# One stream of row tasks per engine for a recurrent attention, a retention and two FFNs on one core

**Trace summary.** How to read it: one execution, slowest core, us unless ns; L and a number is a source line. 1 busy time by engine, 2 the same in 40 slices (tenths; PEclk the granted TensorE clock), 3 DMA queues, 4 the chain that set the end, 5 groups by cost and what they waited for, 6 DMA issues and landing times.

```text
span 879.7 us, 9067 instructions
## 1 busy us (share of the span) xinstructions
PE 784.9 (89%) x3026; PEld 429.4 (49%) x3026; DVE 619.7 (70%) x991; ACT 301.2 (34%) x553; POOL 475.6 (54%) x609
## 2 busy tenths in 40 slices
PE   3979989798989999566788899999999999999987
PEld 2334333233333333112367676667657765866576
DVE  3568999989999999998478735544553554256574
ACT  3442234152415122302557133402521242143364
POOL 3556778768774976554257225613541463166363
PEclk9999999999999999957899799999999999999999
DMA  9202000000000000000053000000000000000013
GB/s 318 91 5 90 1 0 1 0 1 1 0 1 0 1 0 1 0 1 1 0 204 125 14 1 1 2 0 1 1 1 1 0 1 1 1 1 1 0 66 126
DMA packets 10273, 23.29 MB, mean 26 GB/s; under 512 B 2930, under 2 KB 3954, under 8 KB 9204
## 3 DMA queue, kind: packets, MB, share of 16 engines
q1 hardware_dynamic: 10228, 22.72, 7.2%
HBM read 18.53 MB, written 4.19 MB: 26 GB/s over the span
## 4 chain that ended last, share of the span: by engine, by line
PE 52%; DVE 22%; issue 9%; POOL 8%; ACT 5%; SPq 2%; DMA 1%; DVEq 0%; POOLq 0%; ACTq 0%
DVE St L1174 8%; PE bank L486 6%; PE bank L531 6%; PE bank L487 6%; PE bank L488 6%; DVE bank L1070 5%; PE bank L773 5%; POOL AT L1434 3%; DVE xm L1073 3%; PE bank L750 3%; PE bank L595 2%; PE bank L683 2%; PE bank L684 2%; PE bank L763 2%; PE bank L501 2%
## 5 line engine op out<-in xcount | busy, mean ns | idle before, releaser
L1434 POOL TENSOR_TENSOR St<-St,rT 128x512 f32<-128x512 f32 x128 | 157.8, 1235 | 101.9 <-DVE St L1174 101.9
L1174 DVE TENSOR_TENSOR_SCAN St<-dT,bank 128x512 f32<-128x512 f32 x128 | 155.3, 1213 | 1.9
L1434 POOL TENSOR_TENSOR AT<-AT,c_causal 128x128 f32<-128x128 f32 x128 | 62.4, 518 | 117.4 <-ACT AT L800 116.5
L1434 POOL TENSOR_TENSOR xm<-xm,xnT 128x512 f32<-128x512 f32 x80 | 96.9, 1224 | 23.2 <-DVE xm L1073 23.2
L1070 DVE TENSOR_TENSOR bank<-bank,kT 128x512 f32<-128x512 f32 x128 | 86.3, 674 | 0.0
L800 ACT ACTIVATE AT<-bank,c_shrink 128x512 f32<-128x512 f32 (+3 forms) x128 | 55.3, 543 | 83.9 <-PE bank L750 83.9
L557 PE MATMUL bank<-loT,sel_row 128*128 128x512 f32 x96 | 52.8, 592 | 34.8 <-DVE St L1174 34.8
L1070 DVE TENSOR_TENSOR x<-bank,x 128x512 f32<-128x512 f32 x64 | 43.3, 684 | 39.1 <-PE bank L684 15.2
L1380 DVE TENSOR_SCALAR retT<-retT,gc 128x512 f32<-128x512 f32 x16 | 17.2, 1078 | 67.1 <-POOL gc L1434 67.1
L1073 DVE SCALAR_TENSOR_TENSOR xm<-bank,vecs,delta 128x512 f32<-128x512 f32 x80 | 55.6, 742 | 9.1 <-PE bank L501 9.0
L1434 POOL TENSOR_TENSOR loT<-AT,hiT 128x512 fp32r<-128x512 f32 x32 | 44.6, 1398 | 30.4 <-ACT hiT L800 30.4
(11 more groups left out here) (163 smaller groups left out, 1684.2 us busy)
## 6 DMA issues: line engine op xcount, KB each, us to landing
out<-x SPq DMA_DIRECT2D x4, 1024.0 KB, 4.3
x<-x_in SPq DMA_DIRECT2D x1, 2048.0 KB, 9.1
w_wx<-w_in_wx SPq DMA_DIRECT2D x1, 1280.0 KB, 8.1
x<-x_in SPq DMA_DIRECT2D x2, 512.0 KB, 3.9
x<-x_in SPq DMA_DIRECT2D x1, 1024.0 KB, 7.6
x<-w_in_wq SPq DMA_DIRECT2D x1, 1024.0 KB, 9.5
mish<-w_in_q_b SPq DMA_DIRECT2D x1, 1024.0 KB, 5.0
retT<-w_in_k_b SPq DMA_DIRECT2D x1, 1024.0 KB, 4.9
```

Source lines behind the costliest of these rows:

```text
L1174: nc.vector.tensor_tensor_scan(St[:, m % RING, 1:T + 1], dT[:, turn_of(i, m // DV), :], vb.bank(("vb", m, i))[:], 0.0, ALU.mult, ALU.add)\
L1434: nc.gpsimd.tensor_tensor(dst, a, b, op).then_inc(sig.sem, 1)
```

**Old kernel.**

| what | value |
|---|---|
| median of three runs | 881.91 us (880.55 to 881.96) |
| profiled execution: time, span | 881.59 us, 879.7 us |
| TensorE busy | 784.9 us (89%), 3026 matmul records |
| VectorE busy | 619.7 us (70%) |
| GpSimd, ScalarE busy | 475.6 us, 301.2 us |
| scan instructions | 128, of which none before 60 us and none after 420 us |
| first retention product (L486) on the chain of waits | 497.4 us |
| TensorE busy in 60 us: 540 to 600, 640 to 700, 700 to 760, 760 to 820 us | 59.6, 59.6, 59.6, 59.5 us |
| TensorE busy in 820 to 830, 830 to 840, 870 to 880 us | 9.5, 7.3, 4.2 us |
| granted TensorE clock, whole span | 0.961 of full speed |

**Computes.**

```python
x = x + attn_a(layernorm(x))      # x is (4, 512, 512)
x = x + ffn(layernorm(x))         # ffn: layernorm, then a ternary weight and a bias
x = x + attn_b(layernorm(x))
x = x + ffn(layernorm(x))         # the same weights

# attn_a: 16 heads of 16; r, k, v, w (decay), g from token-shifted mixes of x
def step(S, inp):                 # over the 512 tokens
    rt, kt, vt, dt = inp
    kv = kt[..., :, None] * vt[..., None, :]
    ot = einsum('bhk,bhkv->bhv', rt, S + bonus * kv)
    S = dt[..., None] * S + kv
    return S, ot
# then a norm per head, the gate g * sigmoid(g), and Wo

# attn_b: 8 heads of 64; rotated q and k
scores = einsum('bhid,bhjd->bhij', q, k) * decay      # causal
ret = einsum('bhij,bhjd->bhid', scores, v)
ret = (ret - mean) / sqrt(var + EPS) * gn_weight + gn_bias   # over a whole head
out = mish(x @ wg.T) * y @ wo.T
```

**Modification.** The stages disappear as program order. Each engine gets one list of tasks over all rows and all four blocks, written out in an order that was computed from summed durations of the tasks. The FFN of a row runs inside the neighbouring stages: rows 0 and 1 of the first FFN among the scans of row 3, row 2 after the last scan, row 3 inside the first retention row; rows 0 to 2 of the second FFN inside the retention of the rows behind them. PSUM is divided into two rings for the whole program: four banks (`front`) for everything that is projected, transposed or summed, and four (`late`) that belong to spreads and the scan's sums first and to scores, retention and head norms later. Further edits: values are no longer split, so that the spread is plain FP32 with 64 contraction rows; the two low-rank products of decay and gate write 64 rows each of one bank; the gate uses one Silu; layer norms' normalisation is all on ScalarE; the retention's weights are split in eight halves by ScalarE and GpSimd, loaded after the scan's last projections; the decay table of the retention comes one pair at a time.

```diff
-ORDER = (MK, MV, MW, MR, MG)
+ORDER = (MK, MV, MW, MG, MR)
+STRIP = (0, 2, 1, 3)
...
+        norms = [(NA, 0), (NA, 1), (NA, 2), (NA, 3), (NF1, 0), (NF1, 1), (NF1, 2), (NB, 0),
+                 (NF1, 3), (NB, 1), (NF2, 0), (NB, 2), (NF2, 1), (NB, 3), (NF2, 2), (NF2, 3)]
...
         vb = Order(psum[3:6])
         front = Order([psum[n] for n in (6, 0, 1, 2)])
-        scan_sum = psum[7]
...
+        late = Order(psum[3:6] + [scan_sum], after_scan)
...
-            def spread(m, i):
...
-                nc.tensor.matmul(dst[:], sel_row[:, dv % 8, :], vS(i, hf, dv // 8), start=True, stop=True).then_inc(vb_psum.sem, 1)
...
+            def spread(m, i):
+                hf, dv = m // DV, 4 * STRIP[m % 4] + m // 4 % 4
+                rows = (LO, UP)[dv // 8]
+                dst = vb.open(pe, ("vb", m, i), state_ready, i, m + 1)
...
+                nc.tensor.matmul(dst[:], CA["sel_row"][rows, dv % 8, :], vT[turn_of(i, hf)][rows, :], start=True, stop=True)\
+                    .then_inc(vb_psum.sem, 1)
...
+            def project_low(i, chunks):
...
+                    for j in range(2):
+                        s = 2 + j
+                        pe.wait_ge(xm_ready.sem, xm_ready.at(i, s * CC + c + 1))
+                        mm = nc.tensor.matmul(dst[(LO, UP)[j], :], WA["ab_a"][:, c, j * R:(j + 1) * R], xm[s % 3][:, c, :],
+                                              start=(c == 0), stop=(c == CC - 1))
...
+            unit_transposes(NF1, 0, 0, 0); unit_transposes(NF1, 0, 1, 0); spread(5, 3); spread(6, 3); center(1, 2); bonus(0, 3)
+            spread(7, 3); head_sums(0, 3); spread(8, 3); unit_product(NF1, 0, 0); unit_product(NF1, 1, 0)
+            unit_transposes(NF1, 1, 0, 0); spread(9, 3); unit_transposes(NF1, 1, 1, 0); spread(10, 3); spread(11, 3)
...
+            center(1, 3); variance(1, 3); unit_product(NF1, 2, 1); unit_product(NF1, 3, 1); unit_transposes(NF1, 0, 0, 2)
+            project_out(0, 3); unit_transposes(NF1, 0, 1, 2); project_out(1, 3); project_out(2, 3); project_out(3, 3)
+            unit_product(NF1, 0, 2); unit_product(NF1, 1, 2); unit_transposes(NF1, 1, 0, 2); unit_transposes(NF1, 1, 1, 2)
+            transpose_b(0, 0); transpose_b(1, 0); transpose_b(2, 0); transpose_b(3, 0); unit_product(NF1, 2, 2)
+            unit_product(NF1, 3, 2); qk(0, 0, 0); qk(0, 1, 0); project_v(0, 0); project_v(1, 0); project_v(2, 0); scores(0, 0, 0)
...
+            project_out_b(1, 3, 3); project_out_b(2, 3, 3); project_out_b(3, 2, 3); project_out_b(3, 3, 3)
+            unit_product(NF2, 2, 2); unit_product(NF2, 3, 2); unit_transposes(NF2, 0, 0, 3); unit_transposes(NF2, 0, 1, 3)
+            unit_transposes(NF2, 1, 0, 3); unit_transposes(NF2, 1, 1, 3); unit_product(NF2, 0, 3); unit_product(NF2, 1, 3)
+            unit_product(NF2, 2, 3); unit_product(NF2, 3, 3)
...
+                activation(sg[i % 2][:, hf, :], front.bank(("lowb", 1, hf, i))[:], ACT.Silu, sg_ready, bias=V["bg"][:, hf:hf + 1])
...
+            def weight_hi(m):
...
+                nc.scalar.activation(WB[n][0][:, cs, :], raw[:], ACT.Copy).then_inc(b_hi, 1)
...
-            def v_low(hf, i):
...
-            def gate(hf, i):
...
+            def grow(p, i):
...
+                tensor_tensor(retT[:, p, :], late.bank(("ret", p, i))[:], grow_of[:, p % 2, :], ALU.mult, ret_ready)
...
+            kv_product(15, 2); mix(2, 1, 3); kv_product(16, 2); scan(14, 2); scan(15, 2); mix(2, 2, 3); kv_product(17, 2)
+            mix(2, 3, 3); scan(16, 2); kv_product(18, 2); mix(3, 0, 3); mix(3, 1, 3); scan(17, 2); bonus_times_v(0, 2)
...
+            def weight_lo(m):
...
+                nc.gpsimd.tensor_tensor(WB[n][1][:, cs, :], raw[:], WB[n][0][:, cs, :].bitcast(F32), ALU.subtract).then_inc(b_lo, 1)
```

More of the change, by code:

```diff
@@ L41, with __init__, at @@
 class Signal:
-    def __init__(self, ctx, nc, name, per, started):
+    def __init__(self, ctx, nc, name, per):
         self.sem = ctx.enter_context(nc.semaphore(name))
         self.per = per
[L48 to L57, removed]
-        return i * self.per + k
[L61 to L89, removed]
+    def at(self, i, k):
+        assert i >= 0 and 1 <= k <= self.per, (i, k, self.per)
+        return i * self.per + k
 class Order:
-    def __init__(self, banks):
-        self.banks, self.groups, self.place = banks, [], {}
+    def __init__(self, banks, held=()):
+        self.banks, self.groups, self.place = banks, list(held), {}
     def bank(self, key):
@@ L251, in hybrid_block, with split_of, unit_before @@
         F_lo = {n: signal(s + "_lo", 4) for n, s in ((NF1, "f1"), (NF2, "f2"))}
+        units = [(norm, i, u) for norm in (NF1, NF2) for i in range(B) for u in range(2)]
+        def split_of(norm, i, u):
+            return (hiT, loT) if (norm, i, u) == units[-1] else (f_hi, f_lo)
+        def unit_before(norm, i, u):
+            n = units.index((norm, i, u)) - 1
+            return units[n] if n >= 0 else None
         xn_ready = signal("xn_ready", CC)
@@ L326, in hybrid_block, with half_weight @@
         lr_no = {MK: 2, MV: 4, MR: 6, MW: 8, MG: 10}
[L328 to L349, removed]
         def sc_no(p, jt, e):
             return 2 * (p * TT + jt) + e + 1
[L354 to L373, removed]
         wmean = St[:, 1, 1:P + 1]
-        wq_raw, sel_raw = x[:, 3 * TT:4 * TT, :], x[:, 2 * TT:2 * TT + 2, :]
+        wq_raw = x[:, 3 * TT:4 * TT, :]
         bias_raw, two_raw = St[0:2, 0, 1:T + 1], kT[0][:, 0, 0:P]
-        n_loads = len(CA) + 10
+        n_loads = len(CA) + 6
+        b_consts = ("shrink", "causal", "pair_mean")
+        b_loads = len(b_consts) + 2
+        def half_weight(m):
+            return ("q_b", "k_b", "v_b", "g_b")[m // 2], slice(m % 2 * 2, m % 2 * 2 + 2)
         block = ctx.enter_context(nc.Block())
@@ new lines, in _ @@
+            load(wq_raw, weights["wq"], wq_loaded)
+            load(x[:, 2 * TT:3 * TT, :], rows_of(x_in, 2), x_loaded[2])
+            sp.wait_ge(wq_ready, 1)
+            load(x[:, 3 * TT:, :], rows_of(x_in, 3), x_loaded[3])
+            sp.wait_ge(proj_psum.sem, proj_psum.at(B - 1, 8))
+            sp.wait_ge(lowb_psum.sem, lowb_psum.at(B - 1, 4))
+            for m in range(8):
+                n, cs = half_weight(m)
+                if m:
+                    sp.wait_ge(b_lo, m)
+                load(raw[:], weights[n][:, cs, :], raw_loaded)
+                sp.wait_ge(raw_loaded, 16 * (m + 1))
@@ new lines, in _, with grow_pair @@
+            sp.wait_ge(NA.out_psum.sem, NA.out_psum.at(B - 1, TT))
+            sp.wait_ge(state_ready.sem, state_ready.at(B - 1, N_STEPS))
+            for n in ("cos", "sin"):
+                load(CB[n][:], consts[n], rot_loaded)
+            for n in b_consts:
+                load(CB[n][:], consts[n], b_loaded)
+            load(grow_of[:], consts["grow"][:, 0:2, :], b_loaded)
+            load(wo_b[:], weights["o_b"], b_loaded)
+            def grow_pair(p, i):
+                pair = i * PAIRS + p
+                sp.wait_ge(ret_ready.sem, pair - 1)
+                sp.dma_start(grow_of[:, p % 2, :], consts["grow"][:, p, :]).then_inc(grow_loaded[p % 2], 16)
@@ new lines, in store @@
+            def store(i, tiles):
+                sp.wait_ge(NF2.x_added.sem, NF2.x_added.at(i, tiles.stop))
+                sp.dma_start(rows_of(out, i)[:, tiles, :], x[:, i * TT + tiles.start:i * TT + tiles.stop, :]).then_inc(x_stored, 16)
+            for i in range(B):
+                for p in range(PAIRS):
+                    if i or p >= 2:
+                        grow_pair(p, i)
+                if i:
+                    store(i - 1, slice(0, TT))
+            store(B - 1, slice(0, 2))
@@ new lines, in mix @@
+            def mix(s, k, i):
+                n = ORDER[s]
+                dst = [front.open(pe, ("mus", s, c, i), dm_ready, i, s * CC + c + 1) for c in (2 * k, 2 * k + 1)]
+                if i == 0:
+                    pe.wait_ge(wx2_loaded, 16)
+                pe.wait_ge(lr_ready.sem, lr_ready.at(i, lr_no[n]))
+                for e in range(2):
+                    c, rows = 2 * k + e, (LO, UP)[e]
+                    nc.tensor.matmul(dst[e][:], WA["wx2"][rows, n, c * P:(c + 1) * P], lr[rows, n, :], start=True, stop=True)\
+                        .then_inc(mus_psum.sem, 1)
@@ new lines, in project @@
+            def project(s, hf, i, chunks):
+                n = ORDER[s]
+                key = ("proj", n, hf, i)
+                reader, k = (rk_ready, hf + 1) if n == MR else (proj_ready, ready_no[n, hf])
+                dst = front.open(pe, key, reader, i, k) if 0 in chunks else front.bank(key)
+                if i == 0:
+                    pe.wait_ge(*((loaded, 16 * n_loads) if n == MR else (wkv_loaded, 32)))
+                for c in chunks:
+                    pe.wait_ge(xm_ready.sem, xm_ready.at(i, s * CC + c + 1))
+                    w = WA[{MR: "wr", MK: "wk", MV: "wv"}[n]][:, c, hf * P:(hf + 1) * P]
+                    mm = nc.tensor.matmul(dst[:], w, xm[s % 3][:, c, :], start=(c == 0), stop=(c == CC - 1))
```

(215 more changed lines are left out.)

1466 lines of the change are left out of this document (575 added, 891 removed).

**Forecast.** VectorE was taken to bound the scans (end near 416 us), TensorE the retention: start near 448 us, 330 us plus four FFN rows at 10 us plus 5 us waits to 823 us, last row 22 us: 845 us, range 818 to 870.

**Effect.** Change in run time: -1.6%.

The kernel after takes 867.38 us (median of four runs, 867.13 to 867.73), the kernel before 881.93 us beside it. The ratio is 0.9838, with a 95% interval from 0.9821 to 0.9855: faster by 14.5 us, where 37 us were forecast. The gain is clear of the noise but only 1.6%; with a line at 2% the two kernels count as equally fast, an outcome to which the prediction gave a chance of 0.02.

The account below looks back on a forecast made before the run.

Parts of the forecast that it names:

- the risks: Scan stage: FP32 spreads that never overlap add 80 us to TensorE and make it the limit; slower had chance 0.11.
- the sum: Whole kernel: scans end near 416 us, retention starts near 448 us and ends at 823 us, last FFN row to 845 us.
- the other side: Whole kernel: TensorE limits the scan, the retention's rings stall, time ends near 895 us; slower had chance 0.11.
- its 895 us: Whole kernel: end time if spreads never overlap, costing TensorE 80 us, with stalls from two four-bank rings in the retention.
- 4 us a row saved: Scan stage, VectorE: loses the value split (four of 0.69 us a row) and a gate product, about 4 us a row.
- 13 us for the first FFN's statistics and sums: Scan stage, VectorE: two FFN rows add sixteen operations of some 0.68 us, or 13 us with the small ones.
- 25 us to close the fourth row: After the last scan: output projection and its sums close row 3 some 25 us later, FFN row 2 running meanwhile.
- An FFN row of 52 products and transposes: FFN on TensorE: a row of 36 products and 16 transposes costs about 10 us wherever it lies.
- The 45 us of the forecast: Retention: growth over its 330 us, from four FFN rows at 10 us plus 5 us of new waits.
- the 5 us of new waits: Retention: extra waiting of 5 us, added to 330 us and four FFN rows, ending at 823 us.
- the two rings of four banks: Retention: stalls from two four-bank PSUM rings were part of the slower case ending near 895 us.
- forecast 22 us: End of the kernel: the last FFN row alone adds about 22 us, from 823 to 845 us.

**Why the prediction had the direction but the wrong limit in the scan stage.**

**The main cause.** The change moves one product of every scan step, the spread, from FP32R (in the kernel before it took v as a high and a low FP32R part) to plain FP32, and that makes TensorE the limit of the scan stage, where VectorE had been. It costs 43 us, and this is the main reason why the kernel took 867.38 us where 845 us were forecast. With this product alone put back to FP32R the changed kernel took 824.07 us instead of 867.38 us; with this product put into the kernel before, and the value split gone with it, that one took 924.97 us instead of 881.24 us. With 64 us of work taken from VectorE's scans instead, the changed kernel took 861.38 us, only 6 us less, so VectorE was no longer the limit. The granted clock does not explain the cost either: up to the last scan it was 0.95 of full speed before and 0.98 after. The rest of the change is worth 57 us (881.24 to 824.07 us), and some 14 us are what is left of it. One reservation: the kernel with 824.07 us rounds v and has no value split. The split cost VectorE 16 operations of 0.69 us, 11 us, and VectorE is 96% busy in the scan stage of that kernel (309.3 of 320.6 us), so a kernel that keeps it would, as an estimate from these rows, end up to 11 us later; it was not tried.

**The step that failed: the spread stood among the risks and not in the sum.** The prediction described the FP32 spread rightly (two records of 0.45 us in place of one, TensorE becoming the limit), but only as the way in which the time ends on the other side, with 80 us and a chance of one in ten; how 80 us make the 50 us from 845 to its 895 us was not worked out. The sum itself carried the spread at 0 us, without a reason, and left VectorE as the limit. In the kernel before, TensorE was busy for 299 of the 349 us from 70 to 419 us, so there were 50 us to take up and not 80 us; a cost of that size could not vanish, and part of it belonged in the likeliest case. Measured, a lone spread holds TensorE for 1.05 us where its FP32R form holds it for 0.42 us; 0.63 us in 128 steps would be 80 us as forecast. Put into the order of the kernel before, the spread did add 82.5 us of busy time. In the changed kernel, where neighbouring spreads from opposite halves of the partitions overlap (1.06 us for two), it added 53.2 us (350.5 to 403.8 us up to the end of the last scan); 12.4 us of that went into TensorE's idle time, and 40.8 us came through in the scan stage.

The page "FP8 and Floating Point Precision" of the Trainium skill says under "TensorE Precision Notes" that true FP32 takes four passes through the array. The traces agree: an FP32 product of 512 columns leaves two records, which follow each other every 0.44 us (12 in 5.32 us), 0.89 us a product; FP32R records of the same shape in the FFN, one a product, follow each other every 0.23 us (454.21 to 454.44 us in the kernel after), so FP32 takes nearly four times as long.

**A second error hid part of the first: VectorE's side was forecast too heavy.** The prediction let the last scan end at 416 us, from 4 us a row saved against 13 us for the first FFN's statistics and sums. With the spread in FP32R it ends at 390.6 us. VectorE's busy time from 70 us to the end of the last scan fell from 332.7 to 309.3 us there. The 13 us were too much: the statistics of the attention's later rows moved ahead of the first scan, which made room for those of the two FFN rows (eight in the stretch in either kernel), and of the eight sums of the two rows only four came before the last scan. Several operations also became shorter: the bonus product went from 1038 to 737 ns, the product with the norm's scale from 1065 to 736 ns, the last gate product from 1341 to 774 ns. So the forecast end of the scans was wrong twice, by 25 us too late on VectorE and by 41 us too early on TensorE, and the difference of 15 us is what the trace shows (431.4 us). With VectorE's side right and the spread still at nothing, the sum would have come to some 820 us and not 845 us, so it is partly luck that 867.38 us lies inside the forecast range of 818 to 870 us.

**The drain was mis-sized by 8 us.** Forecast were 32 us from the last scan to the retention (25 us to close the fourth row and 7 us that the prediction does not name); the trace has 40.2 us, and 38.7 us with the FP32R spread, so this is not the spread's doing. The scan stage left more than the forecast FFN row over: nearly two of the second row's four output tiles and the products of the whole third row had still to run, and TensorE was busy for 34.8 of the 40.2 us.

**What held.** An FFN row of 52 products and transposes was priced at 10 us wherever it lies. Between the first and the last product of the retention lie the 64 transposes of four rows but only 14 of their 16 output tiles, 190 instructions, and the retention grew by 35.5 us, which makes 9.7 us a row. The 45 us of the forecast were too much because two tiles ran later and the 5 us of new waits did not come: TensorE is busy for all of the 367.6 us, so that the two rings of four banks cost it no idle time there. The end, the last FFN row with these two tiles, took 26.2 us (forecast 22 us), against 50.2 us for the four rows before.

**Reading TensorE's room.** The page "Perfetto Trace Analysis" of the Trainium skill advises, under "Identifying the Most-Contended Engine", to judge TensorE's headroom by the share of peak arithmetic that it reaches and the share of its weight loads, and not by the busy time of its matmuls. The first was not worked out here, and the second does not decide: the weight loads' share of the scan stage is 32% before (110.7 of 349 us) and 34% after (123.1 of 361 us), although TensorE was the limit only after. What tells the two apart is who waits for whom: VectorE's two largest waits for TensorE went from 5.6 us to 35.5 us together between 60 and 340 us.

**What to carry to other kernels.**

When work is moved into a stage to fill idle time, price what the same edit does to the stage's second busiest engine, and put that price into the sum as soon as it exceeds that engine's idle time; here 50 us of idle time stood against 80 us. A change of the operand type of one small product per step deserves the same care as the whole reordering: up to 0.63 us in each of 128 steps gave back 43 of 57 us. And a limit is tested by taking work from the engine that may only look busy: 64 us less on VectorE won 6 us.

**What the runs showed of the hardware that was not expected.**

Two FP32 products of 512 columns that contract 64 rows each, one from the lower and one from the upper half of the partitions, hold TensorE for 1.06 us together when they stand next to each other in its list (median of 21 pairs in the kernel after), and one that stands alone holds it for 1.05 us. Two neighbours from the same half take 1.91 us (median of 41 pairs, in the kernel before with the FP32 spread put in). The page "TensorE: Matmul & The Clock Gate" of the Trainium skill, Part 3, "The mechanism", says that products in different row groups overlap; these traces agree, and show that the order of issue decides whether they do: a spread that stands alone loads its weights at 220.53 us and the next product loads at 221.58 us, while two that stand together begin at 223.49 us and the next product loads at 224.55 us. How much alternating halves are worth to the whole kernel was not tested by itself.
